# A two-layer perceiver kernel: loops written out, and the products with V issued for two or three key tiles at once

**Trace summary.** How to read it: one execution, slowest core, us unless ns; L and a number is a source line. 1 busy time by engine, 2 the same in 40 slices (tenths; PEclk the granted TensorE clock), 3 DMA queues, 4 the chain that set the end, 5 groups by cost and what they waited for, 6 DMA issues and landing times.

```text
span 1237.8 us, 37684 instructions
## 1 busy us (share of the span) xinstructions
PE 1110.2 (90%) x14181; PEld 790.4 (64%) x14182; DVE 862.5 (70%) x1768; ACT 824.4 (67%) x1198; POOL 627.2 (51%) x566
## 2 busy tenths in 40 slices
PE   4799999999999996969998799999999999994644
PEld 2377777777777773348995377777777777774423
DVE  5777777777777747872116777777777777747567
ACT  3387887887887773543444388778787878774645
POOL 4766677766667402421203766777665767401400
PEclk8699999999999997978999699999999999996767
DMA  5644444444444330010103644444444544300000
GB/s 164 164 129 129 125 124 130 112 130 123 123 124 132 84 106 1 1 44 18 51 26 103 148 133 125 134 123 118 117 130 119 136 118 123 82 2 1 1 1 18
DMA packets 143277, 116.72 MB, mean 94 GB/s; under 512 B 47568, under 2 KB 128600, under 8 KB 143192
## 3 DMA queue, kind: packets, MB, share of 16 engines
q1 hardware_dynamic: 143200, 115.68, 34.9%
HBM read 33.26 MB, written 0.52 MB: 27 GB/s over the span
## 4 chain that ended last, share of the span: by engine, by line
PE 80%; DVE 9%; SPq 3%; issue 2%; ACT 2%; DMA 2%; POOL 2%; another core or an unknown queue 0%; POOLq 0%; ACTq 0%; DVEq 0%
PE ps L450 19%; PE ps L422 16%; PE ps L438 15%; PE ps L402 7%; PE ps L396 5%; PE ps L1170 5%; PE ps L1158 4%; SPq L299 2%; DMA arena<-k_parts 1%; PE ps L465 1%; PE ps L428 1%; PE ps L870 1%; PE ps L385 1%; DVE arena L1492 1%; POOL arena L1432 1%
## 5 line engine op out<-in xcount | busy, mean ns | idle before, releaser
L679 DVE TENSOR_REDUCE row_max<-ps 128x1 f32<-128x401 f32 (+1 forms) x1024 | 577.4, 574 | 148.0 <-PE ps L422 124.4
L598 ACT ACTIVATE probs<-ps 128x1024 f32<-128x1024 f32 (+1 forms) x416 | 426.1, 1024 | 93.0 <-PE ps L438 83.5
L422 PE MATMUL ps<-arena,q_max 96*128 96x401 bf16 (+1 forms) x1024 | 350.0, 346 | 10.4 <-DMA arena<-k_parts 4.8
L450 PE MATMUL ps<-probs,v_sb 128*18 128x128 f32 x6656 | 263.4, 276 | 0.7 <-ACT probs L598 0.7
L438 PE MATMUL ps<-q_cur,arena 98*128 98x128 bf16 (+1 forms) x3328 | 256.5, 220 | 0.0
L438 PEld LDWEIGHTS ps<-q_cur,arena 98*128 98x128 bf16 (+1 forms) x3328 | 218.1, 99 | 35.7 <-issue 5.0
L772 POOL TENSOR_TENSOR k_rest<-k_rest,k_parts 128x512 f32<-128x512 f32 (+1 forms) x128 | 122.8, 959 | 165.7 <-ACT k_rest L582 165.5
L450 PEld LDWEIGHTS ps<-probs,v_sb 128*18 128x18 f32 x6656 | 146.6, 97 | 82.5 <-issue 71.5
L422 PEld LDWEIGHTS ps<-arena,q_max 96*128 96x128 bf16 x1024 | 102.0, 100 | 123.5 <-issue 96.6
L612 POOL TENSOR_TENSOR ctx_r<-ctxT,ctx_r 128x512 fp32r<-128x512 f32 x84 | 107.0, 1275 | 135.8 <-ACT ctx_r L606 135.8
L402 PE MATMUL ps<-w_v,ctxT 128*128 128x128 f32 (+1 forms) x832 | 132.3, 281 | 2.0 <-ACT v_sb L591 2.0
(11 more groups left out here) (239 smaller groups left out, 1128.3 us busy)
## 6 DMA issues: line engine op xcount, KB each, us to landing
arena<-k_parts SPq DMA_DIRECT2D x576, 128.0 KB, 2.6
ctxT<-in_ctx SPq DMA_DIRECT2D x96, 256.0 KB, 2.7
arena<-in_w SPq DMA_DIRECT2D x16, 256.0 KB, 2.8
arena<-k_parts SPq DMA_DIRECT2D x192, 16.2 KB, 1.9
q_compact<-q_parts SPq DMA_DIRECT2D x24, 128.0 KB, 2.4
ctxT<-in_ctx SPq DMA_DIRECT2D x32, 32.5 KB, 2.0
x_tok<-in_x SPq DMA_DIRECT2D x1, 512.0 KB, 4.1
out<-x_tok SPq DMA_DIRECT2D x8, 64.0 KB, 1.7
```

The costliest lines, as they stand in the source:

```text
L422: nc.tensor.matmul(ps[:, max_bank(u, ahead), 0:n], q_max[b.par][:, p, :, :], k_stack[b.par][0:QROWS, p, c0:c0 + n], start=True, stop=True) ...
L450: last = nc.tensor.matmul(ps[32 * j:32 * j + VW, PVB, 128 * s:128 * s + 128], v_sb[b.par][0:KT[t], t, p, :], probs[0:KT[t], buf_of(b, t), ...
L598: nc.scalar.activation(probs[0:KT[t], buf_of(b, t), :].rearrange("k (a c) -> k a c", a=2), SC[buf_of(b, t)][0:KT[t], :, :], ACT.Exp).then_ ...
L679: nc.vector.tensor_reduce(row_max[:, j, p:p + 1], ps[:, max_bank(u, ahead), 0:MAX_PART[j][1]], axis=AX.X, op=ALU.max).then_inc(s_red, 1)
```

**Old kernel.**

- time, median of 3 runs: 1236.58 us (1234.75 to 1239.76)
- the profiled execution's own time: 1239.59 us
- its span in the profile: 1237.8 us
- TensorE matmuls busy: 1110.2 us, 90% of the span
- VectorE, ScalarE, GpSimd busy: 862.5, 824.4, 627.2 us
- mean granted TensorE clock: 0.934 of full speed

**Computes.**

```python
x = x + cross_attention0(query=layernorm(x), keys=ctx, values=ctx)   # 16 heads of 8
x = x + causal_linear_attention(layernorm(x))
x = x + mixture_of_experts(layernorm(x))                             # 8 experts, top 2
x = x + cross_attention1(query=layernorm(x), keys=ctx, values=ctx)   # rows masked
x = x + gaussian_attention(layernorm(x))
x = x + quantised_conv_ffn(layernorm(x))
```

```python
q, k, v = split(xn @ Wq + bq), split(ctx @ Wk + bk), split(ctx @ Wv + bv)
out = (softmax(q @ k.T / sqrt(8), axis=-1) @ v) @ Wo + bo
```

**Modification.** All hardware loops become Python loops, so that every batch and every expert is written out; all waits are then on constants. `probs` gets five buffers, taken in the order of a table. The products with V are no longer issued one tile at a time: at tile 0 those of tiles 11 and 12 of the batch before, at tile 2 those of tiles 0 and 1, at tile 5 of 2 to 4, at tile 8 of 5 to 7, at tile 11 of 8 to 10. They stand at the same place within a tile as before, between the second and the third maximum. The matmuls themselves, their number and types stay.

```diff
+PV_AT = {2: (0, 1), 5: (2, 3, 4), 8: (5, 6, 7), 11: (8, 9, 10)}
+PV_NEXT = (11, 12)
+PBUFS = 5
+
+PBUF = [n for block in (5, 5, 4, 4, 4, 4) for n in range(block)]
+PBACK = [next(d for d in range(1, 27) if PBUF[(i - d) % 26] == PBUF[i]) for i in range(26)]
...
-        probs = sb("probs", [128, 2, H * S])
+        probs = sb("probs", [128, PBUFS, H * S])
...
-        def batches(e, L, body, peel=1):
-
-            body(Bt(L, 0, 0), True, False)
-            with e.Fori(1, B // 2 - peel) as i:
-                body(Bt(L, i, 0), False, False)
-            for i in range(B // 2 - peel, B // 2):
-                body(Bt(L, i, 0), False, i == B // 2 - 1)
+        def batches(L, body):
+
+            for i in range(B // 2):
+                body(Bt(L, i, 0), i == 0, i == B // 2 - 1)
...
+        def pbuf(b, t):
+            return PBUF[13 * b.par + t]
...
             for p in range(PAIRS):
                 j, s = p % 4, p // 4
                 last = nc.tensor.matmul(ps[32 * j:32 * j + VW, PVB, 128 * s:128 * s + 128], v_sb[b.par][0:KT[t], t, p, :],
-                                        probs[0:KT[t], buf_of(b, t), 128 * p:128 * p + 128],
+                                        probs[0:KT[t], pbuf(b, t), 128 * p:128 * p + 128],
                                         start=(t == 0 and s == 0), stop=(t == NKT - 1), skip_group_check=True)
...
                         maximum(t, 1)
-                        if t or not (first and b.off == 0):
-                            pe_PV(pe, b if t else b - 1, (t - 1) % NKT)
+                        if t == 0 and not (first and b.off == 0):
+                            for k in PV_NEXT:
+                                pe_PV(pe, b - 1, k)
+                        for k in PV_AT.get(t, ()):
+                            pe_PV(pe, b, k)
                         maximum(t, 2)
...
-            pe_PV(pe, end - 1, NKT - 1)
+            for k in PV_NEXT:
+                pe_PV(pe, end - 1, k)
...
             ac.wait_ge(s_S, nth(13, b, t))
-            wait(ac, s_PV, nth(13, b, t - 2))
-            nc.scalar.activation(probs[0:KT[t], buf_of(b, t), :].rearrange("k (a c) -> k a c", a=2),
+            wait(ac, s_PV, nth(13, b, t - PBACK[13 * b.par + t]))
+            nc.scalar.activation(probs[0:KT[t], pbuf(b, t), :].rearrange("k (a c) -> k a c", a=2),
                                  SC[buf_of(b, t)][0:KT[t], :, :], ACT.Exp).then_inc(s_E, 1)
...
-        def experts(e, body):
-
-            body(0)
-            with e.Fori(1, E_ // 2 - 1) as i:
+        def experts(body):
+
+            for i in range(E_ // 2):
                 body(i)
-            body(E_ // 2 - 1)
```

More of the change, by code:

```diff
@@ L164, in perceiver_kernel @@
         d_kst = [[sem(f"d_kst{n}_{j}") for j in range(NCH)] for n in range(2)]
-        d_out, s_passed = sem("d_out"), sem("s_passed")
+        d_out = sem("d_out")
         d_qc = [sem(f"d_qc{n}") for n in range(2)]
@@ L211, in exists @@
             def exists(self):
-                return not isinstance(self.i, int) or 0 <= 2 * self.i + self.off < B
+                return 0 <= 2 * self.i + self.off < B
             @property
@@ L230, in wait @@
         def wait(e, s, v):
-            if not isinstance(v, int) or v > 0:
+            if v > 0:
                 e.wait_ge(s, v)
-        def batches(e, L, body, peel=1):
-            body(Bt(L, 0, 0), True, False)
-            with e.Fori(1, B // 2 - peel) as i:
-                body(Bt(L, i, 0), False, False)
-            for i in range(B // 2 - peel, B // 2):
-                body(Bt(L, i, 0), False, i == B // 2 - 1)
+        def batches(L, body):
+            for i in range(B // 2):
+                body(Bt(L, i, 0), i == 0, i == B // 2 - 1)
         def unit(t, n):
@@ L271, in perceiver_kernel @@
                 (w_conv[:, :, :], a["wconv"]), (b_conv[:, :], a["bconv"])]
[L273 to L278, removed]
         def at(flat, start, n):
-            return flat[start:start + n] if isinstance(start, int) else flat[bass.ds(start, n)]
+            return flat[start:start + n]
         def sp_ctx(sp, b, j):
-            wait_then_count(sp, s_Vp, nth(4, b - 2, j))
+            wait(sp, s_Vp, nth(4, b - 2, j))
             c0, n = CHUNK[j]
@@ L293, in sp_stack @@
             if reader:
-                wait_then_count(sp, s_S, nth(13, reader, min(4 * j + 3, NKT - 1)))
+                wait(sp, s_S, nth(13, reader, min(4 * j + 3, NKT - 1)))
             wait(sp, s_k3, nth(4, b, j))
@@ L327, in pair @@
                             sp_stack(sp, b + 2, j, reader=b)
-            batches(sp, L, pair, peel=2)
+            batches(L, pair)
             if L == 0:
@@ L564, in pair @@
                                 pe.wait_ge(s_x, nth_pair(b2 - 2))
-            batches(pe, L, pair)
+            batches(L, pair)
             end = Bt(L, B // 2, 0)
-            pe_PV(pe, end - 1, NKT - 1)
+            for k in PV_NEXT:
+                pe_PV(pe, end - 1, k)
             pe_heads_x(pe, end - 2)
@@ L666, in pair @@
                             act_V(ac, b + 1, j)
-            batches(ac, L, pair, peel=2)
+            batches(L, pair)
             act_std(ac, after, 0)
@@ L706, in dve_x @@
             tile = b.i + b.off // 2
-            tile = slice(tile, tile + 1) if isinstance(tile, int) else bass.ds(tile, 1)
+            tile = slice(tile, tile + 1)
             xs = x_tok[:, tile, :].rearrange("q o c -> q (o c)")
@@ L751, in pair @@
                             (dve_x if b.off else dve_norm)(v, b2 - 2)
-            batches(v, L, pair)
+            batches(L, pair)
             end = Bt(L, B // 2, 0)
@@ L782, in pool_q @@
             off = b.number * S
-            src = q_compact[:, :, off:off + S] if isinstance(off, int) else q_compact[:, :, bass.ds(off, S)]
+            src = q_compact[:, :, off:off + S]
             return nc.gpsimd.tensor_tensor(dst, src.unsqueeze(2).broadcast_to([QROWS, PAIRS, 2, S]),
@@ L788, in pool_qcur @@
         def pool_qcur(po, b):
-            wait_then_count(po, s_S, nth(13, b - 2, NKT - 1))
+            wait(po, s_S, nth(13, b - 2, NKT - 1))
             pool_q(po, b, q_cur[b.par][0:QROWS, :, :, :]).then_inc(s_qcur, 1)
         def pool_qmax(po, b):
-            wait_then_count(po, s_mx, nth(UNITS, b - 2, UNITS - 1))
+            wait(po, s_mx, nth(UNITS, b - 2, UNITS - 1))
             pool_q(po, b, q_max[b.par][:, :, :, :]).then_inc(s_qmax, 1)
@@ L826, in pair @@
                     po.wait_ge(d_qc[1], 16 * SLOTS * (L + 1))
-            batches(po, L, pair, peel=2)
+            batches(L, pair)
         LIN, MOE = LN_OF["lin"], LN_OF["moe"]
@@ L1106, in pair @@
                     start, start_b = e * (D * HID), e * HID
-                    if isinstance(i, int) and i == 0:
+                    if i == 0:
                         sp.wait_ge(g_arena, 1)
                     else:
-                        wait_then_count(sp, m_w, i * 2 + (n - 1))
+                        wait(sp, m_w, i * 2 + (n - 1))
                     sp.dma_start(w_1[n], at(flat1, start, D * HID).rearrange("(c h) -> c h", h=HID)).then_inc(d_w1[n], 16)
-                    if not isinstance(i, int) or i:
-                        wait_then_count(sp, m_dn, i * 4 + (2 * n - 2))
+                    if i:
+                        wait(sp, m_dn, i * 4 + (2 * n - 2))
                     sp.dma_start(w_2[n], at(flat2, start, D * HID).rearrange("(h c f) -> h c f", h=128, c=HC)).then_inc(d_exp[n], 16)
                     sp.dma_start(b_1[n][:, :], at(flatb, start_b, HID).rearrange("(h c) -> h c", c=HC)).then_inc(d_exp[n], 16)
-            experts(sp, pair)
+            experts(pair)
         def pe_weight_sum(pe):
@@ L1151, in up @@
                     pe.wait_ge(m_w, i * 2 + (n + 1))
-                if isinstance(i, int) and i == 0 and n == 0:
+                if i == 0 and n == 0:
                     pe.wait_ge(m_x, half + 1)
@@ L1176, in pair @@
                     up(i, k // 2, k % 2)
-                    if k == 1 and isinstance(i, int) and i == 0:
+                    if k == 1 and i == 0:
                         pe.wait_ge(g_sel, 1)
@@ L1188, in pair @@
                         last.then_inc(g_b2, 1)
-                    if k or not isinstance(i, int) or i:
+                    if k or i:
                         down(i, k - 1)
-            experts(pe, pair)
+            experts(pair)
             down(E_ // 2 - 1, 3)
@@ L1214, in pair @@
                         nc.scalar.activation(hT[half][:, c, :], ps[:, UP + c, :], ACT.Gelu_apprx_tanh, bias=b_1[n][:, c:c + 1]).then_inc(m_h, 1)
-                    if k == 1 and isinstance(i, int) and i == 0:
+                    if k == 1 and i == 0:
                         ac.wait_ge(g_selTp, 1)
                         nc.scalar.activation(selT.rearrange("e (a n) -> e a n", a=2), ps[0:E_, 0:2, :], ACT.Copy).then_inc(g_selT, 1)
-            experts(ac, pair)
+            experts(pair)
             act_std(ac, LN_OF["x1"], 0)
@@ L1236, in pair @@
```

(8 more changed lines are left out.)

**Outcome.** New time over old: 1.0298, so slower.

| | before | after |
|---|---|---|
| time, median | 1238.17 us | 1276.28 us (1276.01 to 1281.28) |
| ratio, 95% interval | 1 | 1.0298 [1.0267, 1.0329] |
| span of the profiled execution | 1237.8 us | 1274.2 us |
| matmuls busy | 1110.2 us (90%) | 1107.5 us (87%) |
| mean granted TensorE clock | 0.934 | 0.933 |

The change costs 3.0%, 38 us. The clock is not in it: both kernels have the same mean, and both have a granted clock of 1.00 in the windows of the cross attentions, from 100 to 430 us and from 740 to 1095 us. First the page of the kernel after: its busy line, its chain (part 4, shares of the span) and two of its costliest groups (part 5: busy us, mean ns of one | idle us before them).

A forecast was written before the change was run, and what follows sets the result against it. The prediction took TensorE's own order to bound the cross attentions. Its terms, 67 + 3 - 38 - 13 = 19 us off 1236.6, gave near 1218 us; likeliest 1221 us, 1194 to 1254 for 8 in 10.

The forecast's parts named there:

- TensorE's own order bounds the cross attentions: Cross attentions: matmuls busy 54.88 of 55 us at full clock, so each wait in TensorE's stream is time lost.
- the exponentials hold nothing up: Cross attentions: the exponentials' buffers hold nothing up, so five of them only make the grouping possible; no time given.
- the loops cost perhaps 3 us: Loops' edges and waits: writing the loops out gives perhaps 3 us.
- each product group saved is worth 0.26 us: Products with V: entries fall from 13 to 5 a batch, saving 8 x 0.26 = 2.1 us, over 32 batches 67 us.
- My pitch of 0.024 us: Within a product group: its 16 matmuls start 0.024 us apart, which makes 0.39 us for 16.
- V would wait 0.45 us three times in 28 batches: Tiles 1, 4 and 7, no product left between K and V: V waits some 0.45 us, 38 us in all.
- the copy of the maxima would cost 0.45 us a batch: Around the copy of the maxima: the product that filled this time moves away, about 0.45 us x 30 = 13 us lost.
- the maxima in threes: Maxima without a product between them: VectorE's two banks can delay them a little, mostly inside the same waits; no term.
- The strongest way to the slower side: Products in a row keep paying the 0.17 us exit: only 23 us saved against 51 us of waits, 1262 us.

**Why the prediction was wrong.**

The prediction was 1221 us, 1194 to 1254; the kernel takes 1276.28 us, 1.0298 times the time before, so the side was wrong too. Main cause: the grouping takes the products with V out of eight tiles, and these had covered the time in which ScalarE reads K twice and VectorE reduces the maxima. TensorE, whose order is fixed, now waits for both: V starts 0.89 us after the first of the two maxima ahead of it, whose issue takes 0.36 us. With the grouping alone undone the kernel takes 1239.54 us; with groups, but both ScalarE's second read of K and VectorE's reductions cut to a quarter of the columns, 1237.10 us; with only one of them cut, the read gives 1253.60 us and the reductions 1263.13 us. The same cuts without groups gain next to nothing (1237.75 us).

- That TensorE's own order bounds the cross attentions, so that a wait in it is lost: right. Its matmuls fell from 54.88 to 52.40 busy us in 55, and a batch grew from 26.56 to 27.70 us.
- That the exponentials hold nothing up: right. From 150 to 400 us of the kernel after TensorE never waits for one.
- That the loops cost perhaps 3 us: right in size. Written-out loops with products one at a time have a ratio to the kernel before of 0.9976 [0.9953, 0.9998], or 3 us.
- That each product group saved is worth 0.26 us, 67 us in all: the mechanism was right, the size too large. Three products take 1.44 us and two take 1.00 us, so one more costs 0.44 us, not 0.39, and coming out costs 0.12 us, not 0.17. An entry less saves 0.09 + 0.12 = 0.21 us, 8 x 0.21 = 1.7 us a batch, 54 us in all. My pitch of 0.024 us was too short: the matmuls start 0.027 us apart. Some 13 us of error.
- That V would wait 0.45 us three times in 28 batches, 38 us: right in place and cause, a little small. It starts 0.53 us late, and its four matmuls then take 0.55 us where they take 0.45 without a wait, so the wait costs 0.6 us: 1.9 us a batch, 53 us. Some 15 us of error.
- That the copy of the maxima would cost 0.45 us a batch, 13 us: right in place, a little small. In one batch of each pair, from the start of the transposes in tile 12 to the next maximum, it is 0.97 us with groups and 0.49 us with one product at a time. In the other, from the last scores to that maximum, it is 1.44 us in both kernels, though 0.65 us of product has left it. That is 0.48 and 0.65 us, some 17 us: 4 us of error.
- That the maxima in threes, which VectorE reads out of two banks, would be delayed only "a little, mostly inside the same waits", and so got no term in the sum: this is the step that failed. In the gap between K and V it is so. But in tiles 3 and 6, where K follows two maxima, and in tile 9 they wait by themselves: by the starts in the timeline, the first of two maxima to the one after K takes 1.28 us against 1.05 us with short reductions, twice a batch, and 1.01 against 0.69 us in tile 9. That is about 0.8 us a batch, some 22 us that the sum didn't have. The cut of the reductions recovers 0.49 us of it, because another wait comes up: in tile 10 V then starts 0.37 us after the maximum in place of 0.17, waiting for ScalarE's reads of the short K.

The four errors, 13, 15, 4 and 22 us, all point to the slower side and make 54 us. The prediction's sum was 1218 us, and 1218 + 54 = 1272 us, near the 1276 us measured. The missing term for the maxima is the largest, but put right alone it gives only 1240 us, and the other three without it give 1250 us: the loss of 3% took all of them. The corrected sum by the batch: 1.7 us saved; 1.9 us for V, 0.8 us for the maxima, 0.6 us for the copy; and some 0.1 us gained in tile 0, where a transposition no longer waits for VectorE's normalisation; net 1.5 us lost, where 1.30 us is measured between the groups and one at a time. The rest is within the reading of such starts. Against the kernel before a batch is 1.14 us longer, which over 28 batches makes 32 us of the 38. About 2 us more lie in the last batches of the two cross attentions (25.54 for 24.57 us each) and 4 us between the two.

The strongest way to the slower side was named with 1262 us, but for the wrong reason: it let each product in a row keep paying the way out of the packed group. That cost did go; the waits were dearer, and there was one more kind.

The shares of the span misled here. The page before says that VectorE is busy 70% and ScalarE 67% of the span, which sounds like room. In a tile without a product it isn't there: scores, three maxima and V take 0.45 + 3 x 0.18 + 0.45 = 1.44 us of TensorE, while three reductions take 3 x 0.57 = 1.7 us of VectorE. In a tile with a group VectorE then stands idle (1.14 us before the reduction at 262.49):

```profile
258.11 1.68 DVE L686 TENSOR_REDUCE row_max<-ps 128x1 f32<-128x401 f32 x3 [0.23 <-PE ps L425]
260.16 1.20 DVE L686 TENSOR_REDUCE row_max<-ps 128x1 f32<-128x401 f32 x2 [0.37 <-PE ps L425]
262.49 0.58 DVE L686 TENSOR_REDUCE row_max<-ps 128x1 f32<-128x401 f32 x1 [1.14 <-PE ps L425]
```

With two banks for the maxima it can't work ahead, so what is lost in one tile is not given back in the next.

The Trainium skill, TensorEngine Tiling (Array Packing), section PSUM Bottleneck, warns that packing speeds up TensorE but not the reading of PSUM, which may then become the bottleneck. This trace agrees where TensorE has no product to issue: the packed products, here put in a row, got shorter (213.4 busy us for 263.4), and TensorE then waited for the two engines that read PSUM. Over the whole span these two are not the bottleneck (67% and 64% busy).

What stays open: what the grouping would bring with no wait left, since in every grouped kernel run here some of V's wait or of the maxima's stayed; why V's four matmuls take longer after a wait; and what the 4 us between the two cross attentions are (252.67 for 248.54 us in the traces). The part ahead of the first of these batches took between 79.6 and 85.8 us in the traces of the eight kernels, so sums over a whole execution hold to a few us only.

**What to carry to other kernels.**

Matmuls between a producer and the one that waits for its reader are cover, even where they look like an interruption: before moving them, add up what TensorE has left to do in each gap, tile by tile, and compare it with the reader's chain; a gap just filled opens by nearly all that is taken away (here 0.65 us of matmuls left a gap with 0.15 us to spare, and V started 0.53 us late). Regrouping evened out nothing here: it made some tiles short and others long, and an engine with two buffers is bound in the short ones and idle in the long ones, whatever its share of the span says. To tell which of two waits matters, shorten each of them alone, then both, and run the same cuts on the kernel without the change.

**What the runs showed of the hardware.**

- A group of column-packed fp32 products of 18 rows costs 0.09 us to enter from a full-width matmul, 0.12 us to leave, and 0.44 us for each set of 16 matmuls (27 ns each): from the first start to the next maximum 0.56, 1.00 and 1.44 us for one, two and three sets.
- V lost more than its wait: its four fp32 matmuls take 0.55 us to the next maximum after a wait for ScalarE and 0.45 us otherwise, at a granted clock of 1.00.
- Waits of 0.2 to 0.6 us a few times in a batch did not lower TensorE's granted clock: it is 1.00 of full speed in every window of the grouped kernel between 100 and 430 us, which is the 2.4 GHz level.
